# A softmax-attention layer and the FFN behind it run as one phase: no barrier between, FFN tensors on memory that attention frees, first FFN tiles inside attention's drain

## The chip, the cores and the metric

One Trainium2 chip, of which the program uses one core. The metric is the time of one execution on the device, in microseconds (us); the median of the runs counts. The program is one launch that does a whole two-layer model.

The engines are called as in the profile: PE (TensorE, matmuls and transposes), PEld (its weight loads), ACT (ScalarE), DVE (VectorE), POOL (GpSimd), SP (SyncE, which here only issues transfers). Each engine works through its own instructions in their order; between engines only semaphores make one wait for another.

## The reference, cut to what matters

The input x is 16 images of 512 rows and 256 columns, in float32. Layer 0 is softmax attention with 16 heads of 16 columns and a causal mask, then an FFN whose two weight matrices (256 x 1024 and 1024 x 256) are weighted sums over 32 low-rank products. Layer 1 is linear attention and a linear layer. Each of the four parts stands in the same frame:

```
h = _layernorm(x, axis=-1) * (1 + ca) + sa
x = x + ga * _L0_attn_ref(h, ...)
h = _layernorm(x, axis=-1) * (1 + cb) + sb
x = x + gb * _L0_ffn_ref(h, fc1_A, fc1_B, fc2_A, fc2_B, fc1_logits, fc2_logits)
...
def _L0_ffn_ref(x, ...):
    W1 = _compose_weight(fc1_logits, fc1_A, fc1_B)
    W2 = _compose_weight(fc2_logits, fc2_A, fc2_B)
    h = jax.nn.gelu(jnp.einsum('bsd,df->bsf', x, W1))
    return jnp.einsum('bsf,fd->bsd', h, W2)
```

The scales, shifts and gates (ca, sa, ga, ...) differ from image to image. The FFN of an image needs only that image's attention output.

## The kernel before, in words

The program has four phases, each a block in which every engine has its own list: `setup_phase` (weights of the FFN summed into memory outside the chip's SBUF, modulations, gates), `softmax_phase` (layer 0's attention), `ffn_phase`, and `tail_phase` (layer 1). A phase's tensors and semaphores belong to a `Memory`; when it closes, all engines meet in a barrier, the semaphores are cleared, and there is a second barrier. The image stream lies in DRAM between phases (`x_after0` after attention, `x_after1` after the FFN).

**Matmul precision.** A float32 operand is split in a rounded upper part (`_hi`) and the rest (`_lo`); each product is made of three matmuls, hi x hi, lo x hi and hi x lo (`PASSES`). So each tensor that goes into such a matmul costs an upper copy (ACT or DVE) and a subtraction (DVE).

**softmax_phase.** The loops run over images b; each image's body has 8 pairs of heads p and 5 steps u, so 40 slots. In a slot PE makes one bank of scores (`soft_nat`, from which DVE takes row maxima) for image b, and one bank of transposed scores (`soft_st`, on which ACT makes the exponential) for the pair of heads two pairs earlier. Everything else is put in by a hand-written table `SHARED` of (what, part, image offset, slot): transposes of the maxima (`mt`), of the normalised input (`hT`), q, k and v of the next image, the division of the values (`nrm`), the transpose of the attention output (`aT`) and the output matrix (`o`). POOL masks the exponentials. The values matmuls (`soft_pv`) stand at u = 2. SP copies the split q and k into the packed operand (`soft_pack`, function `fill`, 12 transfers for a group of four heads) and loads and stores the images. Body 16, behind the last image, only drains: the scores of pairs 6 and 7 of image 15, its values, `nrm`, `aT`, `o`, the gate, the addition (POOL) and the store.

**ffn_phase.** For each image 8 column tiles j: an up tile (six matmuls of 128 x 512, `ffn_up`, two banks), a gelu on ACT, a split in hi and lo on DVE, and a down tile (12 matmuls of 128 x 256, `ffn_down`) two tiles later. In between stand the norm of the next image (statistics on DVE, reciprocal root on POOL, `normalise` on ACT, `transpose` on PE, `modulate` on ACT, `split` on DVE) and the gate and addition of the last one. Image 0 has nobody to do its norm ahead of it: it and the split of the FFN's weights stand at the start of the phase, after the barrier.

The class `Norm` holds the norm with its tensors; `Stream` holds the x of all 16 images in SBUF for the FFN, `Weights` the four attention matrices in hi and lo. `next_norm` and `next_weights` are those of the tail, made at the end of the FFN. `bodies` unrolls the first two and last three bodies and loops over pairs of images between.

## Time and profile before

| | |
|---|---|
| median of 3 runs | 1998.3 us (1996.54 to 2000.91) |
| the profiled execution | 1999.43 us |
| its span, first to last instruction | 1997.6 us |
| PE busy | 1873.1 us, 94% |
| DVE, ACT, POOL busy | 70%, 53%, 27% |
| softmax phase, first to last matmul | 150.5 to 984.0 us |
| FFN, first up tile to last down tile | 1005.3 to 1382 us |
| mean granted TensorE clock | 0.97 |

A row of a timeline is the start, the duration, the engine and source line, what it writes and reads, how often, and in brackets how long the engine stood idle before it and what ended that. A row of a table of stretches gives, for each engine, its busy time and number of instructions, then the granted TensorE clock (1.00 is 2.4 GHz, 0.50 is 1.2 GHz), the share of the DMA engines and GB/s.

### The profile page before, as it was taken

The numbers are of one execution on the slowest core, as the hardware profiler recorded it, in microseconds if no ns is written. First come the engines' busy times: TensorE is split into PE (matmuls) and PEld (weight loads), VectorE is DVE, ScalarE is ACT, GpSimd is POOL, SyncE is SP. The second block draws the span as 40 slices with busy tenths as digits, with TensorE's granted clock in tenths as the row PEclk, the third lists the DMA queues.
The fourth block names the chain that finished last, engine by engine and source line by source line (L and its number), as shares of the span: only waits on it lengthen the run. The fifth ranks groups of instructions, "written<-read, shape, count | busy, mean of one in ns | idle before, by whom it ended". The sixth has DMA issues, their size and how long they took to land. (4 is left out here: it accounts for less than half of the span.)

```text
span 1997.6 us, 50078 instructions
## 1 busy us (share of the span) xinstructions
PE 1873.1 (94%) x16538; PEld 1517.6 (76%) x16538; DVE 1398.6 (70%) x4193; ACT 1068.5 (53%) x2005; POOL 545.8 (27%) x802
## 2 busy tenths in 40 slices
PE   7988999999999999999599999997899999999995
PEld 5776677676777677776389999996688888888885
DVE  5547888787878787877366666665576776777663
ACT  3534666666666566665343333332566657566562
POOL 0033222222222222222211112112134343433423
PEclk9997999999999999999889999998899999999998
DMA  8955454454545444444231111101202121111101
GB/s 215 234 139 91 89 100 98 96 99 92 99 95 98 96 97 95 97 90 79 95 120 43 42 42 42 56 28 40 78 26 70 36 68 34 38 64 34 58 26 46
DMA packets 72001, 159.09 MB, mean 80 GB/s; under 512 B 17869, under 2 KB 25510, under 8 KB 71078
## 3 DMA queue, kind: packets, MB, share of 16 engines
q1 hardware_dynamic: 69798, 156.82, 33.0%
q8 instruction: 57, 0.93, 0.2%
q14 instruction: 98, 0.80, 0.1%
q10 hardware_dynamic: 2048, 0.53, 0.1%
HBM read 79.10 MB, written 27.33 MB: 53 GB/s over the span
## 5 line engine op out<-in xcount | busy, mean ns | idle before, releaser
L594 DVE CUSTOM_DVE_ANT_0 soft_nat<-soft_nat,soft_neg_mask 128x512 f32<-128x512 f32 (+3 forms) x1024 | 480.0, 514 | 124.8 <-PE soft_nat L667 106.2
L521 ACT ACTIVATE soft_pT<-soft_st 128x512 f32<-128x512 f32 x640 | 374.8, 600 | 296.2 <-PE soft_st L682 282.3
L499 POOL TENSOR_SCALAR_AFFINE_SELECT soft_pT<-soft_pT 128x256 f32<-128x256 f32 (+1 forms) x384 | 177.8, 485 | 579.2 <-ACT soft_pT L521 541.4
L682 PE MATMUL soft_st<-soft_pack 97*128 97x512 f32 (+3 forms) x1024 | 296.4, 351 | 18.9 <-ACT soft_pT L521 9.2
L667 PE MATMUL soft_nat<-soft_pack 96*128 96x512 f32 (+3 forms) x1024 | 283.0, 338 | 9.2 <-DVE soft_mcol L594 5.0
L667 PEld LDWEIGHTS soft_nat<-soft_pack 96*128 96x128 f32 x1024 | 177.3, 193 | 62.9 <-issue 30.9
L682 PEld LDWEIGHTS soft_st<-soft_pack 97*128 97x128 f32 x1024 | 166.2, 191 | 55.3 <-ACT soft_pT L521 29.8
L1720 ACT ACTIVATE ffn_g<-ffn_up 128x512 f32<-128x512 f32 x128 | 76.7, 599 | 217.8 <-PE ffn_up L1782 217.0
L698 PE MATMUL soft_pv<-soft_pT,soft_vaug 128*32 128x512 f32 (+3 forms) x2048 | 168.6, 448 | 1.5 <-ACT soft_oT L536 1.5
L997 POOL TENSOR_SCALAR_AFFINE_SELECT lin_pT<-lin_pT 128x512 f32<-128x512 f32 x128 | 79.3, 641 | 240.2 <-ACT lin_pT L1023 240.0
L1797 PE MATMUL ffn_down<-ffn_w_hi,ffn_g_lo 128*128 128x256 f32 x512 | 144.8, 283 | 0.0
L1797 PE MATMUL ffn_down<-ffn_w_lo,ffn_g_hi 128*128 128x256 f32 x512 | 144.7, 283 | 0.0
L594 DVE DVE_READ_ACCUMULATOR2_ANT soft_mcol<- 128x1 f32 x1024 | 144.4, 141 | 0.0
L1797 PE MATMUL ffn_down<-ffn_w_hi,ffn_g_hi 128*128 128x256 f32 x512 | 144.2, 282 | 0.0
L698 PEld LDWEIGHTS soft_pv<-soft_pT,soft_vaug 128*32 128x32 f32 x2048 | 54.5, 110 | 103.0 <-issue 96.2
L1754 DVE CAST ffn_g_hi<-ffn_g 128x512 fp32r<-128x512 f32 x128 | 58.3, 456 | 101.4 <-ACT ffn_g L1720 101.3
L1134 DVE TENSOR_TENSOR lin_pT<-lin_st,lin_tri 128x512 f32<-128x512 f32 x128 | 82.0, 682 | 50.0 <-PE lin_st L1223 50.0
L1756 DVE TENSOR_TENSOR ffn_g_lo<-ffn_g,ffn_g_hi 128x512 fp32r<-128x512 f32 x128 | 103.3, 807 | 4.4
L1797 PEld LDWEIGHTS ffn_down<-ffn_w_hi,ffn_g_hi 128*128 128x128 f32 x512 | 97.6, 191 | 5.4
L1797 PEld LDWEIGHTS ffn_down<-ffn_w_lo,ffn_g_hi 128*128 128x128 f32 x512 | 97.6, 191 | 5.0
L1797 PEld LDWEIGHTS ffn_down<-ffn_w_hi,ffn_g_lo 128*128 128x128 f32 x512 | 97.6, 191 | 0.0
L1023 ACT ACTIVATE lin_pT<-lin_st 128x512 f32<-128x512 f32 x128 | 69.8, 600 | 42.6 <-PE lin_st L1223 42.5
(245 smaller groups left out, 4261.1 us busy)
## 6 DMA issues: line engine op xcount, KB each, us to landing
soft_pack<-soft_split SPq DMA_DIRECT2D x768, 64.0 KB, 2.4
set_raw<-in_ab SPq DMA_DIRECT2D x64, 320.0 KB, 15.5
soft_ln_x<-in_x SPq DMA_DIRECT2D x16, 512.0 KB, 3.6
soft_late<-in_x SPq DMA_DIRECT2D x16, 512.0 KB, 3.9
x_after<-soft_late SPq DMA_DIRECT2D x16, 512.0 KB, 2.7
ffn_x<-x_after SPq DMA_DIRECT2D x16, 512.0 KB, 4.1
x_after<-ffn_x SPq DMA_DIRECT2D x16, 512.0 KB, 2.9
lin_ln_x<-x_after SPq DMA_DIRECT2D x16, 512.0 KB, 4.1
```

Of the source, the lines that this page charges most:

```text
L499: e.affine_select(out=part, in_=part, pattern=[[0, part.shape[1]], [1, P]], compare_op=ALU.is_ge, fill=0.0, base=0, channel_multiplier=-1) ...
L521: e.activation(dst, bank[:], ACT.Exp, scale=float(HD) ** -0.5).then_inc(s[f"exp{i}_done"], 1)
L594: mm = e.tensor_tensor_reduce(bank[:, at:at + keys], bank[:, at:at + keys], neg_mask[:, S - keys:S], 1.0, LOWEST, ALU.add, ALU.max, cols[: ...
L667: mm = e.matmul(bank[:, at:at + keys], pack[0:MAX_ROW, 0, hd, P * t:P * t + P], pack[0:MAX_ROW, 1, hd, 0:keys], start=(i == 0), stop=True, ...
L682: mm = e.matmul(bank[:, at:at + S - P * t], pack[0:rows, 1, hd, P * t:P * t + P], pack[0:rows, 0, hd, P * t:S], start=True, stop=True, ski ...
L698: mm = e.matmul(pv[32 * hd:32 * hd + 32, P * j:S], vaug[par][:, j, 4 * G + hd, :], pT[G % 2][:, sl, at:at + S - P * j], start=(j == 0), st ...
L997: e.affine_select(out=rows, in_=rows, pattern=[[0, T], [1, P]], compare_op=ALU.is_ge, fill=0.0, base=0, channel_multiplier=-1).then_inc(s[ ...
L1023: e.activation(pT[part % 2][:, i, :], st[i][:], ACT.Copy).then_inc(s["copied_act"], 1)
L1134: e.tensor_tensor(pT[part % 2][:, i, :].rearrange("p (t x) -> p t x", t=T), st[i][:].rearrange("p (t x) -> p t x", t=T), tri[:].rearrange( ...
L1720: e.activation(g32[:, j % 2, :], up[j % 2][:], ACT.Gelu_apprx_tanh).then_inc(s["gelu_done"], 1)
L1756: e.tensor_tensor(g[1][:, j % RING, :], g32[:, j % 2, :], g[0][:, j % RING, :].bitcast(F32), ALU.subtract).then_inc(s["g_lo_done"], 1)
L1797: mm = e.matmul(bank[:, t % 2 * D:(t % 2 + 1) * D], g[z][:, j % RING, t * P:(t + 1) * P], w2[a][:, j, :], start=(i == 0 and j == 0 and t % ...
```

## The change

`ffn_phase` is gone. A class `Ffn` holds its tensors and its five engine lists, and `softmax_and_ffn_phase` calls `ffn.sync(e)`, `ffn.tensor(e)` and so on right behind the softmax bodies, in the same block. The barrier, the clearing of semaphores and the second barrier between the two are gone.

- **Tensors.** The FFN's w1 lies on `split`, its w2, g and the 16-image x on the space of `pack`, `vaug` and `pT0`, its banks are those of softmax (up on `st`, down on `nat` and `pv`, the transposes on `gen`), its gate lies on `pT1`, the gated product on `oT`. The norm's tensors and the attention weights are now one set (`NormTiles`, `parts`) for the three phases.
- **The first norm as a 17th element.** The norm of the FFN's image 0 takes the places that an image 16 of attention would have: statistics in body 14 (DVE), `normalise` in slots 32 to 35 (ACT), the two `hT` steps in slots 0 and 3 of body 15.
- **The FFN's weights.** The sums for w1 are loaded at the start of body 15 into the q and k weights' places, and split in slots 24 to 32; those for w2 are loaded in slot 25 into `vaug0` and split in the drain.
- **FFN tiles in the drain.** Up tiles 0, 1 and 2 of image 0 stand in slots 12, 17 and 23 of body 16, gelus 0 to 2 in slots 13, 21 and 25, down tile 0 in slot 29 ahead of the output matrix.

```diff
+                if at_end(b, n - 2):
+                    e.wait_ge(s["stored"], 16)
+                    e.wait_ge(norm.s["normed"], T * n)
+                    ffn.norm.load(e, 0)
+                if at_end(b, n - 1):
+                    e.wait_ge(s["qk_ready"], 4 * n)
+                    ffn.load_sums(e, 0)
                 for p in range(8):
+                    if p == 5 and at_end(b, n - 1):
+                        e.wait_ge(s["pv_ready"], 4 * (n - 1))
+                        ffn.load_sums(e, 1)
+                    if p == 3 and at_end(b, n):
+
+                        e.wait_ge(s["st_ready"], 40 * n)
+                        e.wait_ge(s["stored"], 16 * 2)
+                        ffn.res.load(e, 0, 0, 0)
+                        ffn.res.load(e, 1, 1, 0)
...
             store(n - 1)
-            e.wait_ge(s["stored"], 16 * n)
+            ffn.sync(e)
...
+                        if at_end(b, n - 1) and 5 * p + u in (24, 27):
+                            if u == 4:
+                                for G in range(4):
+                                    e.wait_ge(s[f"packed{G}"], PACKED * n)
+                            ffn.upper(e, 0, u // 4 ^ 1)
+                        if at_end(b, n) and 5 * p + u in (22, 23):
+                            if u == 2:
+                                e.wait_ge(s["pv_ready"], 4 * n)
+                            ffn.upper(e, 1, u - 2)
+                        if at_end(b, n) and 5 * p + u in (13, 21, 25):
+                            ffn.gelu(e, 0, {13: 0, 21: 1, 25: 2}[5 * p + u])
...
+                    if at_end(b, n - 1) and slot_ in (28, 32):
+                        ffn.lower(e, 0, (slot_ - 28) // 4)
+                    if at_end(b, n) and slot_ in (16, 22, 32):
+                        if slot_ == 16:
+                            e.wait_ge(s["pv_ready"], 4 * (n - 1) + 3)
+                        ffn.split(e, 0, {16: 0, 22: 1, 32: 2}[slot_])
+                    if at_end(b, n) and slot_ in (25, 26):
+                        ffn.lower(e, 1, slot_ - 25)
...
+                        if at_end(b, n):
+                            if 5 * p + u in (12, 17):
+                                e.wait_ge(s[f"exp{p - 2}_done"], 20 * n)
+                            if 5 * p + u in (12, 17, 23):
+                                ffn.up_tile(e, 0, {12: 0, 17: 1, 23: 2}[5 * p + u], 0)
+                            if 5 * p + u == 29:
+                                e.wait_ge(s["max_done"], 40 * n)
+                                ffn.down_tile(e, 0, 0, 0)
...
+    RING, EARLY_UP, EARLY_DOWN = 4, 3, 1
...
-            weights, norm = Weights(m, a["w_attn1"], by_parity=(2,)), Norm(m, mid[1], consts, *pair(1, 0), copies=1)
-            with Memory(nc, "ffn") as own:
-                ffn_phase(nc, own, n, mid[0], mid[1], summed, gates[1], consts, pair(0, 1), weights, norm)
```

PE's list at the end of softmax. Before, from the last values matmuls (`soft_pv`) on; `soft_gen` takes the shared steps, `soft_on` is the divided attention output:

```order
L698 MATMUL soft_pv<-soft_pT,soft_vaug 32x512 x4
L698 MATMUL soft_pv<-soft_pT,soft_vaug 32x128 x4
L711 MATMUL soft_gen<-top_ident,soft_oT 128x128 x4
L698 MATMUL soft_pv<-soft_pT,soft_vaug 32x384 x4
L698 MATMUL soft_pv<-soft_pT,soft_vaug 32x256 x4
L711 MATMUL soft_gen<-top_ident,soft_oT 128x128 x4
L741 MATMUL soft_gen<-top_ident,soft_on 128x128 x8
L750 MATMUL soft_gen<-soft_w_hi,soft_aT_hi 128x256 x2
```

The same stretch after the change; an up tile now writes `soft_st` and reads its weights from `soft_split`, a down tile writes `soft_nat`:

```order
L797 MATMUL soft_pv<-soft_pT,soft_vaug 32x128 x4
L1816 MATMUL soft_st<-top_ln_h_hi,soft_split 128x512 x4
L1816 MATMUL soft_st<-top_ln_h_lo,soft_split 128x512 x2
L810 MATMUL soft_gen<-top_ident,soft_oT 128x128 x4
L797 MATMUL soft_pv<-soft_pT,soft_vaug 32x384 x4
L797 MATMUL soft_pv<-soft_pT,soft_vaug 32x256 x4
L1816 MATMUL soft_st<-top_ln_h_hi,soft_split 128x512 x4
L1816 MATMUL soft_st<-top_ln_h_lo,soft_split 128x512 x2
L810 MATMUL soft_gen<-top_ident,soft_oT 128x128 x4
L1816 MATMUL soft_st<-top_ln_h_hi,soft_split 128x512 x4
L1816 MATMUL soft_st<-top_ln_h_lo,soft_split 128x512 x2
L843 MATMUL soft_gen<-top_ident,soft_on 128x128 x8
```

Three up tiles have come between the values, the two `nrm` transposes and the `aT` transposes; the twelve matmuls of down tile 0 follow behind the last row, and then the output matrix.

ACT's list in the drain after the change; `soft_g` is the gelu's output, `soft_ffn_w_hi` the upper part of w2:

```order
L598 ACTIVATE soft_oT<-soft_pv 128x512
L1795 ACT_TABLE_LOAD
L1795 ACTIVATE soft_g<-soft_st 128x512
L598 ACTIVATE soft_oT<-soft_pv 128x512
L1795 ACTIVATE soft_g<-soft_st 128x512
L1781 ACTIVATE soft_ffn_w_hi<-soft_vaug 128x1024 x2
L1795 ACTIVATE soft_g<-soft_st 128x512
L652 ACTIVATE soft_aT_hi<-soft_gen 128x512 x2
L231 ACTIVATE top_ln_n<-soft_ffn_x,soft_ffn_ln_nmr,soft_ffn_ln_rstd 128x256 x4
L1795 ACTIVATE soft_g<-soft_st 128x512 x3
```

Before, only the two copies to `soft_oT` and the two to `soft_aT_hi` stood here. The normalisation of image 1 (four rows in one, L231) stands ahead of gelu 3.

## Rows read from the trace of the kernel before

**Rows 1.** The page: busy share and granted clock in 40 slices.
```profile
PE   7988999999999999999599999997899999999995
...
PEclk9997999999999999999889999998899999999998
```

**Rows 2.** Stretches: bodies 14, 15, drain, gap, FFN's start, its second image.
```profile
866.20:915.90 49.70, 49.41 (x370) 36.37 (x370) 39.76 (x148) 30.71 (x62) 13.70 (x27) 1.00 0.48 89
915.90:960.80 44.90, 41.36 (x315) 27.99 (x313) 34.79 (x140) 26.58 (x54) 13.52 (x26) 1.00 0.30 64
960.80:984.00 23.20, 16.34 (x126) 10.50 (x124) 5.45 (x14) 8.68 (x17) 6.97 (x11) 0.93 0.16 52
984.00:1005.30 21.30, 1.97 (x9) 1.57 (x8) 7.15 (x18) 7.54 (x11) 2.48 (x3) 0.61 0.66 271
1005.30:1021.30 16.00, 15.96 (x85) 13.97 (x86) 10.20 (x24) 6.50 (x11) 1.52 (x2) 0.87 0.18 67
1021.30:1044.70 23.40, 23.40 (x154) 21.34 (x153) 15.14 (x33) 8.21 (x14) 4.03 (x4) 1.00 0.28 86
```

**Rows 3.** Timeline of PE, the drain and the start of the FFN.
```profile
970.52 1.28 PE L698 MATMUL soft_pv<-soft_pT,soft_vaug 128*32 128x512 f32 x16 [1.52 <-ACT soft_oT L536]
...
975.94 1.06 PE L741 MATMUL soft_gen<-top_ident,soft_on 128*128 128x128 f32 x8 [0.90 <-DVE soft_on L630]
978.67 0.77 PE L750 MATMUL soft_gen<-soft_w_hi,soft_aT_hi 128*128 128x256 f32 x2 [1.67 <-DVE soft_aT_lo L636]
...
983.61 0.39 PE L750 MATMUL soft_gen<-soft_w_hi,soft_aT_lo 128*128 128x256 f32 x2
999.87 1.97 PE L231 MATMUL ffn_hT<-top_ident,ffn_ln_n 128*128 128x128 f32 x8 [15.87 <-ACT ffn_ln_n L225]
1005.34 1.22 PE L1782 MATMUL ffn_up<-ffn_ln_h_hi,ffn_w_hi 128*128 128x512 f32 x2 [3.50 <-DVE ffn_ln_h_lo L259]
```

**Rows 4.** Timeline of PE in the FFN, from up tile 5 on.
```profile
1018.46 0.63 PE L1782 MATMUL ffn_up<-ffn_ln_h_hi,ffn_w_hi 128*128 128x512 f32 x2
...
1019.85 0.28 PE L1797 MATMUL ffn_down<-ffn_w_hi,ffn_g_hi 128*128 128x256 f32 x1
...
1021.28 1.03 PE L231 MATMUL ffn_hT<-top_ident,ffn_ln_n 128*128 128x128 f32 x8
```

**Rows 5.** Timeline of ACT, drain and start of the FFN.
```profile
973.67 0.60 ACT L536 ACTIVATE soft_oT<-soft_pv 128x512 f32<-128x512 f32 x1 [3.29 <-PE soft_pv L698]
...
997.75 2.07 ACT L225 ACTIVATE ffn_ln_n<-ffn_x,ffn_ln_nmr,ffn_ln_rstd 128x256 f32<-128x256 f32 x4 [20.06 <-POOL ffn_ln_nmr L213]
999.73 1.99 ACT L1708 ACTIVATE ffn_w_hi<-ffn_x 128x1024 fp32r<-128x1024 f32 x2
...
1004.96 1.28 ACT L1720 ACT_TABLE_LOAD   x1
```

**Rows 6.** Timeline of DVE, the same.
```profile
994.13 1.41 DVE L195 BATCH_NORM_STATS2 ffn_ln_stats<-ffn_x 128x6 f32<-128x256 f32 x4 [9.40 <-DMA ffn_x<-x_after]
...
1000.80 2.36 DVE L1742 TENSOR_TENSOR ffn_w_lo<-ffn_x,ffn_w_hi 128x1024 fp32r<-128x1024 f32 x2 [4.46 <-ACT ffn_w_hi L1708]
1003.08 0.42 DVE L257 CAST ffn_ln_h_hi<-ffn_ln_h 128x512 fp32r<-128x512 f32 x1
1003.53 0.69 DVE L259 TENSOR_TENSOR ffn_ln_h_lo<-ffn_ln_h,ffn_ln_h_hi 128x512 fp32r<-128x512 f32 x1
```

**Rows 7.** Timeline of SP's transfers, from body 15 to the FFN.
```profile
932.68 8.20 SPq L425 DMA_DIRECT2D soft_pack<-soft_split  x12
...
990.23 0.35 SPq L130 DMA_DIRECT2D ffn_x<-x_after  x1
```

**Rows 8.** Waits of PE in body 15 (total, times, longest).
```profile
PE soft_st L682 <- DMA soft_pack<-soft_mrow: 2.3, 4, 0.8
```

**Rows 9.** Timeline of ACT in body 15, behind the exponential of slot 24.
```profile
943.50 1.78 ACT L521 ACTIVATE soft_pT<-soft_st 128x512 f32<-128x512 f32 x3 [0.90 <-PE soft_st L682]
```

**Rows 10.** The page's DMA issues: engine, count, KB each, us to landing.
```profile
soft_pack<-soft_split SPq DMA_DIRECT2D x768, 64.0 KB, 2.4
```

More of the change, by code:

```diff
@@ L170, in __init__ @@
         self.minus_mean = m.sb(f"{name}_minus_mean", [P, T])
-        self.n = m.sb(f"{name}_n", [P, T, D])
-        self.h32 = m.sb(f"{name}_h32", [P, C, S])
-        self.h = [[m.sb(f"{name}_h{i}_{part}", [P, C, S], F32R) for part in ("hi", "lo")] for i in range(copies)]
         self.s = {}
@@ L190, in statistics @@
         if t == 0:
-            if self.loads:
+            if self.loads and not (self.stream and not (isinstance(b, int) and b == 0)):
                 e.wait_ge(self.s["x_loaded"], 16 * (b + 1))
@@ L295, in split, with softmax_and_ffn_phase @@
             self.split_piece(e, stage, i)
-def softmax_phase(nc, m, n, x_in, x_out, weights, norm, gates, consts, late, sums_stored):
+def softmax_and_ffn_phase(nc, m, n, x_in, x_mid, x_out, weights, norm, gates, gates1, consts, late, summed, sums_stored,
+                          mods1, tiles, next_weights, next_norm):
     k = consts
     wt = weights.parts
-    pack = m.sb("pack", [P, 2, HEADS, S], F32R)
     split = m.sb("split", [P, 4, C, S], F32R)
@@ L341, in softmax_phase, with live, read @@
             "aT": (s["aT_lo_done"], C), "o": (s["gated_done"], 2), "mt": (s["mrow_done"], 8)}
+    def live(what, bb):
+        return valid(bb, n + 1) if what == "hT" else valid(bb, n)
+    def read(what, part, bb):
+        if what == "hT" and isinstance(bb, int) and bb == n:
+            return ffn.norm.s["h32_done"], part + 1
+        sem, per = READ[what]
+        return sem, per * bb + part + 1
     ACT_STEPS = {"mt": (("mt", 0),), "hT": (("hT", 1),), "v": (("v", 1),), "aT": (("aT", 1),),
@@ L363, in bank_free @@
             what, part, off, _ = SHARED[at]
-            if valid(body + off, n):
-                sem, per = READ[what]
-                e.wait_ge(sem, per * (body + off) + part + 1)
+            if live(what, body + off):
+                e.wait_ge(*read(what, part, body + off))
                 return
@@ L382, in due @@
                 bb = b + off - (at + later) // SLOTS
-                if (at + later) % SLOTS == slot_ and valid(bb, n):
+                if (at + later) % SLOTS == slot_ and live(what, bb):
                     yield step, part, bb, bank_of(j)
@@ L400, in head, with at_end, flat @@
         return 2 * p + gi
+    def at_end(b, k):
+        return isinstance(b, int) and b == k
+    def flat(tile, names):
+        axes = " ".join(names)
+        return tile[:].rearrange(f"p {axes} -> p ({axes})")
+    ffn = Ffn(m, n, x_mid, x_out, summed, gates1, consts, mods1, next_weights, next_norm, tiles, s,
+              w1=[split[:, 2 * z:2 * z + 2].rearrange("p a c s -> p (a c s)").rearrange("p (c f) -> p c f", c=C) for z in range(2)],
+              w2=[w2[z][:] for z in range(2)],
+              raw=[[wt[i][:, 0:2].rearrange("p a c d -> p (a c d)").bitcast(F32) for i in range(2)],
+                   [flat(vaug[0], "thx")[:, 1024 * i:1024 * i + 1024] for i in range(2)]],
+              stage=flat(late, "itd"),
+              x=x[:], g=[g[z][:] for z in range(2)],
+              gate=flat(pT[1], "ax")[:, 0:n * D].rearrange("p (b d) -> p b d", b=n),
+              gated=flat(oT, "as").rearrange("p (t d) -> p t d", t=T), h1=aT,
+              up=st, down=[[nat[0], nat[1]], [nat[2], pv]], hT=gen)
     with nc.Block() as block:
@@ L486, in body @@
                         norm.rsqrt(e, b + 2)
+                    if p == 5 and at_end(b, n - 2):
+                        ffn.norm.rsqrt(e, 0)
                     bp, q = pair_of(b, p)
@@ L713, in shared @@
                 if what == "hT":
-                    norm.transpose(e, bb, part, bank)
+                    if at_end(bb, n):
+                        ffn.norm.transpose(e, 0, part, bank)
+                    else:
+                        norm.transpose(e, bb, part, bank)
                 if what == "qk":
@@ L1838, in pair @@
             return mods[layer][:, 2 * which + 1], mods[layer][:, 2 * which]
+        parts = [top.sb(f"w_{part}", [P, 4, C, D], F32R) for part in ("hi", "lo")]
+        tiles = NormTiles(top, "ln")
+        next_weights = Weights(top, "lin", a["w_attn1"], parts, by_parity=(2,))
+        next_norm = Norm(top, mid[1], consts, *pair(1, 0), tiles, name="lin_ln")
         with Memory(nc, "soft") as m:
-            weights, norm = Weights(m, a["w_attn0"]), Norm(m, a["x"], consts, *pair(0, 0), copies=1)
+            weights, norm = Weights(m, "soft", a["w_attn0"], parts), Norm(m, a["x"], consts, *pair(0, 0), tiles)
             late = m.sb("late", [P, 2, T, D])
```

413 lines of the change are left out of this document (229 added, 184 removed).

## The prediction

> **What bounds the kernel now.** I read the page first. PE is at 9 tenths or more in most slices, and the fraction is lost in a few: the setup, and three seams between phases. The seam of this change is the slice with a 5, and the granted clock falls with it [rows 1]. The table of stretches takes that slice apart [rows 2]: bodies 14 and 15 of softmax have PE busy for 49.41 of 49.70 and 41.36 of 44.90 us; the drain for 16.34 of 23.20 at a granted clock of 0.93; the gap behind it for 1.97 of 21.30; then the FFN starts, PE without a pause but at a mean clock of 0.87, until it is at 23.40 of 23.40 at 1.00. So from the FFN's first up tile PE sets the time, and ahead of it the chain of norm, barrier and loads does. Every microsecond by which PE comes earlier to a given place in the FFN is a microsecond of the end, since from that place on PE's list is the same and it never waits.
>
> As that place I take the transposes of the FFN's image 1, which stand behind up tile 5 and down tile 3 of image 0: 1021.28 us before [rows 4]. The rest is to find when PE reaches them after the change.
>
> **What the gap consists of.** Attention's last matmul of the output matrix starts at 983.61 and ends at 984.0 [rows 3]. Gate, addition, store and barrier last until the next phase's first load is issued at 990.23 [rows 7]; statistics start at 994.13 when it has landed [rows 6], the transposes at 999.87, and the first up tile at 1005.34, behind the split of h, which itself stands behind w1's subtractions (2.36 us) on DVE [rows 3, 6]. That is 21.3 us. All of it that belongs to image 0's norm and to w1 moves into bodies 14 and 15; the store, the barrier and the loads no longer lie on PE's path. From 1005.34 to 1021.28 PE takes 15.94 us. At the full clock the same work takes less: an up tile lasts from 1018.46 to 1019.85, 1.39 us, and a down tile from there to 1021.28, 1.43 us [rows 4]; six and four of them make 8.34 + 5.72 = 14.1 us. The slow clock behind the gap thus costs 1.9 us.
>
> **The drain, worked out anew.** Durations are those of the rows; PE's order is that of the second piece of its list.
> - Values of the last group, first half: 970.52, done at 971.75 [rows 3]. Up tile 0 follows, until 973.1. Its inputs were made in body 15, its bank is free since the last exponentials.
> - The `nrm` transposes (four, 0.6, as eight take 1.03 [rows 4]) until 973.7, values second half (1.25) until 975.0, up tile 1 until 976.4.
> - ACT: table load (1.28 [rows 5]) from 970.4, under cover of its 3.29 us idle; gelu 0 until 973.7; the copy of `soft_pv`, 973.67 before, now starts at 975.0, 1.35 us later, since it waits for the values behind up tile 0; gelu 1 from 976.4 to 977.0; w2's two uppers (1.99 [rows 5]) until 979.0; gelu 2 until 979.6; the two `aT` copies until 980.8.
> - PE: last `nrm` transposes 976.4 to 977.0, up tile 2 until 978.4.
> - DVE: split of gelu 1 (1.1, as 0.42 + 0.69 for h [rows 6]) until 978.15, reciprocal and product (the hop from `nrm` to `aT` transposes, 0.90 of PE's idle at 975.94 [rows 3], holds them; 0.7) until 978.9, w2's subtractions (2.36) until 981.3, `aT` subtractions (two of 0.69 [rows 6]) until 982.6, split of gelu 2 until 983.7.
> - PE: `aT` transposes 978.9 to 980.0, idle 1.35 until w2 is there, down tile 0 from 981.3 to 982.8, output matrix first half (1.4 at the full clock) until 984.2, idle 0.7 for the gated product, second half until 986.4.
>
> So attention ends 2.4 us later than its 984.0, but three up tiles and one down tile (5.6 us) are done. From 986.4: up 3, down 1, up 4, down 2 take until 992.0. Up tile 5 must wait for gelu 3, and that stands on ACT behind the normalisation of image 1. Its chain is now the late one: gated product until 987.1, statistics on DVE and reciprocal root on POOL as for image 0 in the old trace, where 3.6 us lie between the start of the statistics at 994.13 and that of normalise at 997.75 [rows 5, 6], until 990.7, normalise (2.07 [rows 5]) until 992.8, gelu 3 until 993.4. PE idles 1.4 us. Up tile 5 and down tile 3 end at 996.2. Against 1021.28 that is **25.1 us** earlier.
>
> **What bodies 14 and 15 pay.** These are not shown by the trace in the new mixture, so they get bounds.
> - Body 14 gets statistics (1.41 us of DVE and some small ones [rows 6]) and normalise (2.07 of ACT [rows 5]), on engines busy for 39.76 and 30.71 of 49.70 [rows 2]. Bound: 0 to 2. Bodies 12 and 13 carry the same work. I take 0.3.
> - Body 15 gets 8 transposes on PE (1.03 [rows 4], on a PE with 3.5 us idle), two modulations and two uppers on ACT (1.3 + 2.0), two splits and two subtractions on DVE (2.2 + 2.4, onto 34.79 of 44.90). Lower bound 0; upper bound all three engines' added work in series, 8.9. I take the transposes in full, 1.0, since PE is nearest to full.
> - ACT's first upper waits until the last of the 12 transfers of `fill` is in. Their issues run from 932.68 to 940.88 [rows 7]; the last issue starts at about 940.3 and lands 2.4 us later [rows 10], at 942.7 to 943.2. ACT reaches the place at 942.6, where its 0.90 us of idle begins, behind the exponential of slot 24 [rows 9]; 943.2 + 1.0 puts the next exponential at 944.2 instead of 943.50. Behind it PE's transposed scores wait. I take 0.5.
> - The two loads of 1 MB (w1 at the start, w2 in slot 25) run beside ACT's small transfers of the row maxima, for which PE already waits 2.3 us in 4 pieces in this body [rows 8]. Bound: 0, or one more such wait for each of the pairs behind a load, at twice the longest 0.8: 3.2. I take 0.7.
>
> Together 2.5 us, with bounds of 0 and 14.
>
> The Trainium skill speaks against the change here: its page "DMA: Bandwidth & Descriptors", section "Issuing engines are not separate DMA queues", says that transfers started by different engines end up on the same 16 DMA engines and interleave. By it the bulk loads of SP do slow the small ones of ACT, however early they are issued; the waits for row maxima are the place in this trace to which it applies, and the term above is of that kind.
>
> **Elsewhere.** The barrier between FFN and tail stays; it now clears more semaphores. The two softmax bodies' loop, the FFN's loop and the tail issue the same work. I cost these at 0 to 0.3 and take 0.2. In the FFN the gate's load and image 2 are issued behind attention's last store, at about 989; the first is needed when image 0 is gated, some 20 us later, the second in body 1, at about 1002, so both are hidden; without cover each would cost its landing, 4 us.
>
> **The sum.** 25.1 - 2.5 - 0.2 = 22.4 us. The profiled execution took 1999.43 for a span of 1997.6, so it would take 1977.0. It lies 1.1 above the median of the runs shown, so the median would be **1976 us**.
>
> **The rivals.**
> - *The drain stays slow* (chance 0.19). PE's clock fell to the half in the old drain: eight transposes at 975.94 took 1.06 us, as at full clock, but two matmuls of the output matrix at 978.67 took 0.77, against 0.39 at 983.61 [rows 3]. Ahead of it stood three idle pieces. The new drain keeps two pieces of 1.35 and 0.7 and the one of 1.5 at its start. If the clock falls at 980 and comes back only in the FFN, down 0, the output matrix and the next tiles (some 5 us of work) cost double, and with the bounds of body 15 nearer their middle (5 instead of 2.5) the gain is 22.4 - 5 - 2.5 = 14.9: 1983.4 us. For it speaks the old drain; against it that up tiles fill its idle pieces.
> - *More than counted* (0.07). If bodies 14 and 15 hide everything and image 1's chain is shorter, the 2.5 and the 1.4 come back: 1972 us.
> - *Slower* (0.03). The FFN's tensors lie on softmax's, and x, g, gate and gated product have new places and banks. If this made an image's 23.40 us longer, by a bank or buffer that comes free later, it would be paid 15 times: from 1.5 us an image on it eats the gain, and at 2 us the kernel takes 2006. Against it: PE never waits in that stretch and DVE and ACT are busy for only 15.14 and 8.21 of 23.40 [rows 2], so a delay would first have to use up their slack.
> - *No gain* (0.02). The head only moves: the norm of image 1, with its load behind attention's store, would be what the FFN waits for in place of image 0's. Then the store at about 988.5 and again 4 us of load and 11 us from statistics to the up tile bring PE to its old place. The order of SP's transfers speaks against it: images 0 and 1 are loaded ahead of the last store.
>
> The forecast itself, a gain of 19 to 25.5 us, has 0.69.
>
> **Range and chances.** The forecast's own range is 1972.5 to 1979.5. The larger gain lies at its lower edge and the slow drain above it, so 8 times in 10 the time should be within 1971.5 and 1983.0. Changes under 0.2%, 4 us, can't be told from none in this kernel. Faster than that 0.95, within it 0.02, slower 0.03.
>
> **What would show it.** PE's first up tile should start about 974 (with 2.5 us from bodies 14 and 15), directly behind the values, and the transposes of image 1 about 999. The idle slice should be gone from PE's row and the clock should stay at 1.00 through the seam. Body 14 should be as long as before and body 15 some 2 us longer. PE should wait once, about 1.4 us, for gelu 3 ahead of up tile 5, and not behind it. The FFN's images should keep 23.4 us. The prediction would be wrong if body 15 grew by more than 5 us, if the clock fell in the drain, or if PE waited for down tile 0's weights for longer than the 1.35 us above.

## The result, and the profile after

The changed kernel takes a median of **1976.9 us** (1968.2 to 1977.4, 4 runs), the kernel before 1997.5 beside it (1996.5 to 2000.9): a ratio of **0.988, interval 0.9855 to 0.9907**. The prediction was 1976 with a range of 1971.5 to 1983, and the chances put 0.95 on faster. The profiled execution took 1977.43 for a span of 1975.6, against 1999.43 and 1997.6.

The page of the changed kernel, busy share and granted clock in 40 slices:

```profile
span 1975.6 us, 50062 instructions
...
PE   7988999999999999999899999996999999999995
...
PEclk9997999999999999999999999998999999999998
```

The slice with the 5 is gone, and so is the dip of the clock to 8 in it [rows 1]. In its place stands an 8. The table of stretches shows what it holds: body 14, body 15, the drain to the end of the output matrix, the rest of the FFN's image 0, and its image 1.

```profile
864.50:914.10 49.60, 49.40 (x371) 36.26 (x369) 41.33 (x158) 32.51 (x66) 14.87 (x29) 1.00 0.53 108
914.10:963.60 49.50, 44.26 (x320) 29.36 (x319) 38.73 (x146) 29.88 (x58) 13.67 (x26) 0.97 0.34 81
963.60:989.98 26.38, 20.92 (x159) 14.39 (x159) 10.71 (x22) 13.53 (x23) 7.36 (x12) 1.00 0.28 86
989.98:999.94 9.96, 8.75 (x57) 7.76 (x56) 5.36 (x17) 3.63 (x7) 2.51 (x3) 1.00 0.67 257
999.94:1023.40 23.46, 23.46 (x155) 21.35 (x154) 15.21 (x33) 8.19 (x14) 4.04 (x4) 1.00 0.40 142
```

Against [rows 2]: body 14 is as long as before, with 1.6 and 1.8 us more of DVE and ACT in it. Body 15 is 49.5 instead of 44.9, and its mean clock 0.97 instead of 1.00. The drain is 26.4 long instead of 23.2, at clock 1.00 instead of 0.93. The gap of 21.3 us with 1.97 of PE is gone.

So that all kernels can be compared, I cut each trace at the same instructions: the first and the last bank of scores (`soft_nat`) of body 15, the FFN's first up tile, and the transposes of its image 1. In us:

| | length of body 15 | PE busy in it | falls of the clock in it | last `soft_nat` to up tile 0 | last `soft_nat` to the transposes | last up tile of the FFN to the end |
|---|---|---|---|---|---|---|
| before | 44.5 | 41.1 | 0 | 45.0 | 60.95 | 620.2 |
| before, second profile | 44.8 | 41.0 | 0 | 43.8 | 60.0 | 620.2 |
| changed | 49.5 | 44.4 | 1 | 11.4 | 36.4 | 618.9 |
| changed, second profile | 51.8 | 45.5 | 2 | 11.4 | 36.4 | 618.7 |
| no early tiles | 48.9 | 44.5 | 1 | 23.0 | 37.1 | 618.6 |
| norm behind, no early tiles | 49.8 | 45.6 | 1, long | 35.6 | 52.2 | 623.6 |
| wait at the seam | 49.3 | 44.3 | 1 | 11.4 | 43.0 | 619.4 |
| no loads of w1 and w2 | 46.6 | 42.7 | 0 | 11.4 | 36.4 | 618.6 |
| w1's split cut | 48.1 | 43.6 | 1 | 11.4 | 38.0 | 618.2 |
| better order | 49.3 | 44.2 | 1 | 11.4 | 32.4 | 623.4 |
| w1 in pieces | 47.1 | 42.5 | 0 | 11.4 | 36.4 | 620.9 |
| better order, second profile | 46.8 | 42.5 | 0 | 11.4 | 32.4 | 618.8 |
| better order and pieces | 50.6 | 45.1 | 2 | 11.4 | 32.4 | 618.7 |

A fall is a stretch of body 15 in which the granted clock is at 1.2 GHz.

The 22.0 us between the two spans of the first profiles: 24.5 come back between the last `soft_nat` and the transposes (60.95 against 36.41), and body 15 gives up 5.0 of them. 1.8 more lie ahead of body 15, where the change issues nothing of its own until body 14, which is no longer or shorter. The FFN's loop gives up 0.7, and what stands behind the FFN gains 1.3.

The drain went as it was worked out, only 3.2 us later (up tile 0 at 974.95, not 971.75): body 15 is 5.0 longer and starts 1.8 sooner. PE's timeline of the changed kernel; these are its up tile 0, every idle piece from there to the transposes, and the transposes:

```profile
974.95 1.20 PE L1816 MATMUL soft_st<-top_ln_h_hi,soft_split 128*128 128x512 f32 x4
...
982.44 1.06 PE L843 MATMUL soft_gen<-top_ident,soft_on 128*128 128x128 f32 x8 [0.76 <-DVE soft_on L728]
...
984.70 0.35 PE L1834 MATMUL soft_nat<-soft_ffn_w_hi,soft_ffn_g_hi 128*128 128x256 f32 x1 [1.20 <-DVE soft_ffn_w_lo L1787]
...
988.51 0.50 PE L852 MATMUL soft_gen<-top_w_hi,soft_aT_hi 128*128 128x256 f32 x2 [0.78 <-DVE soft_late L742]
...
997.00 1.20 PE L1816 MATMUL soft_st<-top_ln_h_hi,soft_split 128*128 128x512 f32 x4 [1.21 <-ACT soft_g L1795]
...
999.94 1.04 PE L237 MATMUL soft_gen<-top_ident,top_ln_n 128*128 128x128 f32 x8
```

The names: `soft_st` is here the up tile's bank, `top_ln_h_hi` image 0's h, `soft_ffn_w_lo` w2's lower part, `soft_late` the gated product, `soft_g` gelu 3. PE waits 1.20 us for w2 (1.35 was worked out), 0.78 for the gated product (0.7), 1.21 for gelu 3 (1.4), and 0.76 ahead of the `aT` transposes (0.5, from 978.4 to 978.9 in the working).

In body 15 the trace shows what was not counted. PE's timeline, two places:

```profile
916.02 0.51 PE L781 MATMUL soft_st<-soft_pack 97*128 97x512 f32 x1 [1.56 <-DMA soft_pack<-soft_mrow]
...
938.15 0.50 PE L781 MATMUL soft_st<-soft_pack 97*128 97x512 f32 x1 [1.49 <-DMA soft_pack<-soft_mrow]
...
939.98 2.36 PE L797 MATMUL soft_pv<-soft_pT,soft_vaug 128*32 128x512 f32 x16
942.27 0.80 PE L766 MATMUL soft_nat<-soft_pack 96*128 96x384 f32 x2
...
946.62 0.50 PE L781 MATMUL soft_st<-soft_pack 97*128 97x512 f32 x1 [0.40 <-ACT soft_pT L583]
```

Two waits of 1.5 us for row maxima, where the longest before was 0.8 [rows 8] (1.1 in its second profile). And behind the second one 16 values matmuls take 2.36 us; the same 16 at 970.52 before took 1.28 [rows 3]. The windows around it show why, a clock that falls to the half for 3.4 us and then comes back:

```profile
936.30:939.90 3.60, 2.12 (x11) 1.18 (x9) 2.61 (x15) 1.93 (x5) 1.36 (x3) 1.00 0.54 93
939.90:943.30 3.40, 3.40 (x21) 1.71 (x21) 0.74 (x4) 1.02 (x3) 0.00 (x0) 0.50 0.62 111
943.30:946.60 3.30, 2.93 (x16) 2.07 (x16) 2.58 (x11) 2.65 (x5) 1.40 (x3) 1.00 0.90 297
```

PE was busy for 2.12 of the 3.60 us ahead of the fall, then for all of 3.40 at 1.2 GHz, then at 2.4 GHz again.

### The profile page after: what moved, and what is told of

Read it like the earlier page. It is cut to its first block and busy times, and to the rows that moved or that the text cites. A ratio compares the mean times of both kernels' runs of the same rounds, so it can differ in the third digit from the quotient of the medians.

```text
span 1975.6 us, 50062 instructions
## 1 busy us (share of the span) xinstructions
PE 1870.4 (95%) x16538; PEld 1514.4 (77%) x16538; DVE 1397.6 (71%) x4193; ACT 1067.3 (54%) x2005; POOL 545.0 (28%) x802
## 5 line engine op out<-in xcount | busy, mean ns | idle before, releaser
L1795 ACT ACTIVATE soft_g<-soft_st 128x512 f32<-128x512 f32 x128 | 76.3, 597 | 214.3 <-PE soft_st L1816 214.0
L1802 DVE CAST soft_ffn_g_hi<-soft_g 128x512 fp32r<-128x512 f32 x128 | 58.3, 456 | 103.1 <-ACT soft_g L1795 103.0
L1834 PE MATMUL soft_nat<-soft_ffn_w_hi,soft_ffn_g_hi 128*128 128x256 f32 x384 | 108.3, 282 | 1.2 <-DVE soft_ffn_w_lo L1787 1.2
L1834 PE MATMUL soft_nat<-soft_ffn_w_hi,soft_ffn_g_lo 128*128 128x256 f32 x384 | 108.4, 282 | 0.0
L1834 PE MATMUL soft_nat<-soft_ffn_w_lo,soft_ffn_g_hi 128*128 128x256 f32 x384 | 108.3, 282 | 0.0
L1804 DVE TENSOR_TENSOR soft_ffn_g_lo<-soft_g,soft_ffn_g_hi 128x512 fp32r<-128x512 f32 x128 | 103.2, 806 | 4.4
L1139 ACT ACTIVATE lin_oT<-lin_pv 128x512 f32<-128x512 f32 x64 | 37.9, 592 | 97.8 <-PE lin_pv L1369 97.8
L217 POOL TENSOR_TENSOR soft_ffn_ln_rstd<-soft_ffn_ln_veps,top_minus_half 128x4 f32<-128x4 f32 x16 | 18.5, 1158 | 230.1 <-DVE soft_ffn_ln_veps L213 230.1
L1834 PEld LDWEIGHTS soft_nat<-soft_ffn_w_hi,soft_ffn_g_hi 128*128 128x128 f32 x384 | 72.9, 190 | 6.8 <-issue 1.4
```

Of the source, the lines that this page charges most:

```text
L1795: e.activation(self.g32[:, j % 2, :], self.up[j % 2][:], ACT.Gelu_apprx_tanh).then_inc(s["gelu_done"], 1)
L1804: e.tensor_tensor(g[1][:, r, :], self.g32[:, j % 2, :], g[0][:, r, :].bitcast(F32), ALU.subtract).then_inc(s["g_lo_done"], 1)
L1834: mm = e.matmul(bank[:, t % 2 * D:(t % 2 + 1) * D], self.g[z][:, j % self.RING, t * P:(t + 1) * P], self.w[1][a][:, j, :], start=(i == 0 a ...
```

## The experiments

All ratios are to the kernel before, run beside on the same chip, with a 95% interval in brackets. The first five repeat the two kernels and take the change apart.

**The kernels again.** The changed one (no edit):

> The changed kernel unchanged, to see how steady the stages of its profile are. If body 15's longer time (49.5 us against 44.5) is made by the change, it is 48 to 50 again; if most of it was the one fall of PE's clock at 940 us and such falls come by chance, it is 46 to 48. From the start of body 15 to the transposes of image 1 it took 85.9 us (105.4 before the change).

Measured: 1976.7 us, ratio 0.9898 [0.9882, 0.9914]. Its second profile has the stretch behind body 15 equal to 0.03 us and what stands behind the FFN to 0.2, but body 15 is 51.8 instead of 49.5, and the clock falls twice in it:

```profile
924.90:928.60 3.70, 3.70 (x24) 2.33 (x17) 2.04 (x10) 1.02 (x3) 0.00 (x0) 0.54 0.00 1
942.00:945.60 3.60, 3.60 (x22) 1.82 (x21) 0.95 (x5) 1.12 (x4) 0.00 (x0) 0.53 0.60 116
```

And the one before (no edit):

> The kernel before, profiled once more, to see how steady its body 15 is. If its 44.5 us belongs to the kernel it is 44 to 46 again, with PE's clock at the full level through the body; if the fall of the clock that all five changed kernels show there comes by chance, it may show here too, with 46 to 48 us.

Measured: 1997.1, ratio 1.001 [0.9997, 1.0023]; body 15 takes 44.8 us again and its clock stays at 1.00. So in neither profile of the old kernel does the clock fall in body 15. Its drain, though, is not the same: the fall at the output matrix [rows 3] is missing, and the whole drain runs at full clock:

```profile
957.00:980.70 23.70, 15.64 (x130) 9.85 (x129) 6.13 (x15) 8.67 (x17) 7.87 (x13) 1.00 0.15 51
```

So the old drain's fall comes in one profile and not in the other. Against this profile the stretch gives 23.6 us (60.0 against 36.4), not 24.5.

**No early tiles.** No FFN tile runs in the drain; the norm as a 17th element stays, and no barrier.

```
-    RING, EARLY_UP, EARLY_DOWN = 4, 3, 1
+    RING, EARLY_UP, EARLY_DOWN = 4, 0, 0
```

(and gelus, splits and tiles 0 to 2 taken from attention's slots; `ffn.vector` starts behind the last values.)

> The changed kernel without FFN tiles in attention's drain: the three up tiles, three gelus and splits and down tile 0 stand behind attention. Theory A (my sum): attention ends 2.9 us earlier, but PE then has 5.6 us more to do behind it and no longer stalls 1.2 us for gelu 3, so the transposes of image 1 come 1.2 to 1.5 us later; 0.07% slower. Rival B (the clock): without tiles in the drain PE's clock falls there, and the output matrix and the first FFN tiles run at 1.2 GHz, 4 to 6 us later, 0.2 to 0.3%.

Measured: 1975.6, ratio 0.9893 [0.9879, 0.9907]; to the transposes 37.1 instead of 36.4. The clock did not fall in this drain either, though PE idles for a third of it:

```profile
962.50:985.50 23.00, 15.40 (x131) 9.81 (x130) 7.62 (x16) 11.86 (x20) 7.43 (x12) 1.00 0.28 98
985.50:999.60 14.10, 14.10 (x87) 12.39 (x86) 8.52 (x23) 5.45 (x10) 3.32 (x3) 1.00 0.67 261
```

The early tiles are worth 0.7 us in the stretch and nothing that the times can tell. Without them attention ends 3.5 us sooner (its last output matmul 23.2 us behind the last `soft_nat`, not 26.7), image 1's norm starts sooner with it, and PE's tile work, once begun, no longer waits.

**The norm behind.** As no early tiles, and image 0's norm stands behind attention again, by all engines' lists; still no barrier, and w1 still loaded and split in body 15.

```
-        return valid(bb, n + 1) if what == "hT" else valid(bb, n)
+        return valid(bb, n)
...
+            ffn.norm.rsqrt(e, 0)
             ffn.gpsimd(e)
...
+            ffn.norm.all_statistics(e, 0)
...
+            for c in range(C):
+                ffn.norm.split(e, 0, c, 0)
             ffn.vector(e)
...
+            for c in range(C):
+                ffn.norm.transpose(e, 0, c, gen[c])
             ffn.tensor(e)
```

> As the one without early tiles, and also the norm of the FFN's image 0 is done behind attention instead of as a 17th element; no barrier. Theory A (the norm's chain is the larger half of the old gap): against the kernel without early tiles the first up tile comes 9 to 10 us later and the clock costs 2 more, 10 to 12 us in all, less the 1 to 2 us that bodies 14 and 15 get back. Rival C (the barrier, the store and the loads were most of the gap): only 3 to 5 us slower.

Measured: 1993.5, ratio **0.9986 [0.9976, 0.9997]**, 18 us slower than no early tiles; 15.1 of them lie between the last `soft_nat` and the transposes. Most of the gain of the change hangs on this one piece. PE's timeline has two idle pieces in place of one, and the windows show the clock down from the drain into the FFN:

```profile
992.85 1.94 PE L237 MATMUL soft_gen<-top_ident,top_ln_n 128*128 128x128 f32 x8 [6.57 <-ACT top_ln_n L231]
...
997.16 2.07 PE L1812 MATMUL soft_st<-top_ln_h_hi,soft_split 128*128 128x512 f32 x4 [2.37 <-DVE top_ln_h_lo L265]
```

```profile
961.50:992.80 31.30, 17.19 (x130) 11.21 (x129) 10.23 (x27) 12.66 (x23) 9.94 (x15) 0.83 0.32 114
992.80:1013.70 20.90, 18.48 (x92) 15.93 (x93) 10.25 (x26) 8.29 (x13) 1.21 (x2) 0.77 0.28 114
```

Up tile 0 comes 12.65 us later, and the work from there to the transposes takes 2.4 longer at the lower clock (16.55 against 14.1). Body 15 is 0.9 longer, and this profile also took 5.0 us more behind the FFN (618.6 against 623.6), a place that comes back below. What the seam gives here, 8.8 us (60.95 against 52.15), body 15 takes back with 5.3: that is why lifting the barrier without the norm is worth so little.

**A wait at the seam.** The changed kernel with its early tiles, but every engine waits for attention's last store ahead of the rest of the FFN.

```
+            e.wait_ge(s["stored"], 16 * n)
             ffn.tensor(e)
```

(the same ahead of `ffn.gpsimd`, `ffn.scalar`, `ffn.vector`.)

> The changed kernel with the early tiles, but PE, ACT, DVE and POOL wait for attention's last store to land before they go on with the FFN, which is what the barrier made them do (its own 1.4 us of signals is left out). Theory A: PE waits about 5 us at up tile 3, the clock falls for 1 to 2 us of cost, the stall for gelu 3 goes away; image 1's transposes come about 5 us later, 0.25% slower. Rival C: the barrier was most of the gain, 10 us or more.

Measured: 1985.4, ratio 0.9938 [0.9926, 0.995], 8.7 us slower than the changed kernel; 6.6 in the stretch. The wait was 5 us and the clock fell behind it, both as expected; but the fall cost more than the 1 to 2 us put down for it:

```profile
997.25 2.07 PE L1820 MATMUL soft_st<-top_ln_h_hi,soft_split 128*128 128x512 f32 x4 [5.06 <-DMA x_after<-soft_late]
```

```profile
997.20:1002.60 5.40, 5.35 (x19) 4.77 (x20) 2.02 (x10) 1.63 (x4) 1.22 (x2) 0.50 1.04 429
1002.60:1008.60 6.00, 6.00 (x38) 5.42 (x38) 2.88 (x6) 2.13 (x4) 0.00 (x0) 0.94 0.31 122
```

5.4 us at the half clock cost about 2.7, and the 0.94 of the next row some 0.3 more; the wait for gelu 3, 1.2, is gone in exchange: 5.1 + 3.0 - 1.2 = 6.9, against 6.6 measured. So with the norm ahead, the store that the barrier made all engines wait for is worth 8.7 us, and not the 3 us that the barrier is worth with the norm behind. Of the profile's 9.1 us, 2.2 lie ahead of body 15.

**Body 15: loads or added work?** It grew by 4.4 to 7.3 us in the first five profiles of kernels that carry its new work. Two theories: SP's two loads of 512 KB each delay ACT's small transfers of row maxima, or ACT and DVE with w1's split are late for PE. The first leaves the loads out (the FFN's weights are then wrong):

```
-                    ffn.load_sums(e, 0)
...
-                        ffn.load_sums(e, 1)
...
-        e.wait_ge(self.s[f"sums_loaded{f}"], 32)
```

> The changed kernel without the loads of the FFN's summed weights (two of 512 KB at the start of body 15, two in its slot 25); what is split in their place is old data, so the FFN's weights are wrong. Theory D (the loads hold up the small transfers of the row maxima, and PE's longer waits for these make its clock fall): body 15 takes 45.5 to 47 us instead of 48.9 to 51.8, with no wait of more than 1 us and no fall of the clock; 2 to 4 us faster in all. Rival E (the added work of ACT and DVE is what lengthens the body): it stays at 49 to 50.

Measured: 1974.5, ratio 0.9895 [0.9873, 0.9916]; body 15 takes 46.6, as the first theory said, but a wait of more than 1 us, which it excluded, is still there. The second splits 8 of w1's 1024 columns (w1 is then wrong), with all loads in place:

```
+        k = 8 if f == 0 else 1024
+        e.activation(self.half(self.w[f][0], i)[:, 0:k], self.raw[f][i][:, 0:k], ACT.Copy).then_inc(self.s["w_hi_done"], 1)
```

(and the same in `lower`.)

> The changed kernel with the split of w1 in body 15 done on 8 columns instead of 1024 in each of its four operations, so 2.0 us less work of ACT and 2.4 of DVE; most of w1 is not made. Theory D: body 15 stays at 49 to 50 us, less the 0.4 that PE waits for the exponential behind the first upper. Rival E: it falls to 46 or 47.

Measured: 1977.2, ratio 0.9902 [0.988, 0.9924]; body 15 takes 48.1, between what the two theories said (49 to 50, 46 or 47). The waits of PE in body 15, of the changed kernel and then without the loads (engine, tile, what it waits for: total, times, longest):

```profile
PE soft_st L781 <- DMA soft_pack<-soft_mrow: 3.7, 4, 1.6
```

```profile
PE soft_st L779 <- DMA soft_pack<-soft_mrow: 2.2, 3, 1.4
```

So 2.9 us less without the loads and 1.4 less without the split. But the two are not of one kind: without the loads the clock does not fall in the body, without the split it falls once, as in the changed kernel. The first wait, 1.56 at 916.02, is for a transfer of maxima that ACT issued at 911.47, behind two loads that SP had issued just ahead:

```profile
909.74 0.33 SPq L1776 DMA_DIRECT2D top_w_hi<-summed  x1
910.11 0.73 SPq L1776 DMA_DIRECT2D top_w_lo<-summed  x1
```

Without them this wait isn't there. The loads don't make it alone, though: the kernel with the norm behind has the same two loads at the same place, and its first wait is 0.23 us. Nor is any of its waits for maxima in body 15 over 0.7:

```profile
PE soft_st L777 <- DMA soft_pack<-soft_mrow: 2.5, 5, 0.7
```

So there is a third candidate that the two experiments leave in place: image 0's norm in bodies 14 and 15. The wait in the middle of body 15 is 1.3 to 1.7 us long in all ten profiles with that norm there, with the loads or without, and at most 0.7 in the one without it (0.8 and 1.1 in the kernel before). How the norm's steps delay the maxima no run here separates.

And the clock can fall without a long wait for maxima: it did with the norm behind, for 10.2 us, with a wait for maxima of 0.44 us ahead of its start and one of 1.14 for an exponential across it:

```profile
940.90:951.10 10.20, 9.81 (x43) 6.92 (x43) 5.44 (x20) 5.84 (x12) 1.64 (x3) 0.50 0.16 62
```

In the run without loads the wait of 1.4 in the middle of the body is there (929.00 to 932.40, PE busy 1.97 of 3.40), and the clock stayed:

```profile
929.00:932.40 3.40, 1.97 (x18) 1.44 (x11) 2.28 (x10) 1.09 (x2) 1.36 (x3) 1.00 0.70 146
932.40:935.80 3.40, 3.40 (x28) 1.99 (x28) 1.52 (x6) 2.17 (x5) 0.00 (x0) 1.00 0.56 93
```

**w1 in pieces.** Eight loads of 256 columns, two behind each third transfer of `fill`, instead of two large ones at the body's start.

```
+                        for k in (2 * i, 2 * i + 1):
+                            ffn.load_piece(e, k)
```

> The changed kernel with w1's sums loaded in 8 pieces of 128 KB, two behind each third transfer of the first group that body 15 packs, in place of two of 512 KB ahead of them. Theory D: no small transfer of row maxima has more than a piece or two ahead of it, the first wait of 1.5 us in body 15 falls under 0.8, the clock stays up, and the body takes 46 to 47.5 us; 2 to 3 us faster. Rival F (the amount of data counts, not its place): 49 again.

Measured: 1975.1, ratio 0.9888 [0.9872, 0.9905]; body 15 takes 47.1, the first wait is gone, the clock does not fall. The wait in the middle is still 1.7. 2 to 3 us were expected; the times, 1.6 below the changed kernel's, don't tell. The last run below shows that the clock isn't kept up by the pieces.

**A better order in the drain.** Four up tiles in it, down tile 0 between the two halves of the output matrix, w2's subtractions spread, image 1's normalise behind gelu 3 instead of ahead of it.

```
-                        if at_end(b, n) and 5 * p + u in (13, 21, 25):
-                            ffn.gelu(e, 0, {13: 0, 21: 1, 25: 2}[5 * p + u])
+                        if at_end(b, n) and 5 * p + u in (13, 21, 31, 32):
+                            ffn.gelu(e, 0, {13: 0, 21: 1, 31: 2, 32: 3}[5 * p + u])
...
-                            if 5 * p + u == 29:
+                            if 5 * p + u == 34:
...
-                if j == 2 and valid(b + 1, n):
+                if j == (4 if isinstance(b, int) and b == 0 else 2) and valid(b + 1, n):
```

> The changed kernel with the drain put in another order. A fourth up tile covers the wait for the attention output's lower part; down tile 0 goes between the two halves of the output matrix; the last division goes ahead of the split of gelu 1 on DVE, one w2 subtraction behind the lower parts; and image 1's normalisation goes behind gelu 3. My theory: PE's idle pieces of 0.76, 1.20, 0.78 and 1.21 us shrink to about 1 us in sum, so the last scores matmul to image 1's transposes takes 33.5 us instead of 36.4, 0.15% faster. Rival: the chain of attention's output moves back as far as tiles are put ahead of it, as with the first three tiles, which gained nothing that the times show; under 1 us.

Measured: 1976.4, ratio 0.9897 [0.9875, 0.9919]. In the stretch it does what it was made for, 32.4 instead of 36.4 (33.5 was expected), and PE has one idle piece of 0.64 left between 980 and 1003:

```profile
983.74 0.48 PE L852 MATMUL soft_gen<-top_w_hi,soft_aT_hi 128*128 128x256 f32 x2 [0.64 <-DVE soft_aT_lo L734]
```

The profile lost it again behind the FFN, in code that the two share. There PE waits twice for 7.8 us between FFN and tail in both, the clock is low around these waits, and here it was low for longer than in the changed kernel. First the changed kernel, then this one:

```profile
1350.00:1400.00 50.00, 33.69 (x269) 27.41 (x268) 20.64 (x47) 13.68 (x23) 10.82 (x20) 0.80 0.13 41
```

```profile
1350.00:1400.00 50.00, 32.95 (x240) 25.54 (x238) 19.45 (x43) 13.02 (x23) 11.86 (x22) 0.69 0.12 41
```

To tell this from the order's doing, once more:

> The kernel with the other drain once more. Its profile had the last scores matmul to image 1's transposes 4.0 us shorter, but the stretch behind the FFN's last up tile 4.5 us longer (623.4 against 618.9), with the clock low for 30.7 us there instead of 20.5, and its times were the changed kernel's. If the long low clock behind the FFN comes by chance, the profile shows 618 to 620 and the median is 1971 to 1974; if it belongs to the kernel, 623 again and 1976.

Measured: 1969.4, ratio **0.9868 [0.9851, 0.9885]**; the same 32.4, 618.8 behind the FFN, and body 15 at 46.8 with its clock at 1.00, although w1 is loaded here in two large pieces:

```profile
911.90:958.90 47.00, 42.61 (x321) 28.71 (x320) 38.73 (x146) 29.91 (x58) 13.86 (x27) 1.00 0.35 85
```

Over both sets of runs the better order has a median of 1972.4 in 10 runs, the changed kernel 1976.7 in 9; their ranges overlap nearly wholly (1968.3 to 1980.9, 1968.2 to 1981.8), and the two sets of the better order differ by 7 us. The 4 us are what the stretch shows, in all its three profiles.

**Better order and pieces:**

> Both edits together. Both gains add: 4.0 us in the drain and 2 to 3 in body 15, so 1970 to 1971 by the stages, and up to 4.7 more where the clock is low for longer behind the FFN.

Measured: 1969.5, ratio 0.9859 [0.9842, 0.9875], no different from the better order alone. Beside the kernel with the pieces and the old order, run with it, these are the times that best show that the order pays: 1966.9 to 1972.8 against 1973.2 to 1976.3, 5.6 us between the medians. Body 15 takes 50.6, with two falls of the clock: the pieces don't keep it up.

## Why the prediction was right, and where it was not

- **The drain and the gap, 25.1 us: right.** From the last `soft_nat` to the transposes 35.9 us were worked out (996.2 - 960.33) and 36.4 measured; the gain was 24.5 us, or 23.6 against the second profile of the kernel before. The four idle pieces stand where they were put, none off by more than 0.3 us.
- **Which part of it pays** wasn't said in the prediction, and behind it I had it wrong: I took the norm for 10 to 12 us and the early tiles for 1.2 to 1.5. It is 15.1 for the norm, of which 2.4 is the clock, and 0.7 for the tiles. To lift the barrier and load w1 early, with the norm behind, is worth 3 us (0.14%). The parts don't stand alone, though: with the norm ahead the wait for the last store is worth 8.7, and without the norm in bodies 14 and 15 early tiles would have nothing to work on.
- **The clock at 1.00 through the seam: right**, and the 1.9 us for the slow clock of the old start too: with no early tiles the same work, up tile 0 to the transposes, takes 14.1 us at 1.00 (37.07 - 22.95), the 14.1 that was worked out. The rival of a slow drain didn't come about in either profile of the changed kernel, and no early tiles shows that up tiles in the idle pieces weren't what kept it out: that drain idles for 7.6 of 23.0 us at 1.00. But it can come about: with w1's split cut the drain's code is unchanged, and there the clock did fall, behind the waits of 0.76 and 1.20, in one of the five profiles of this drain, as it does in one of two of the old drain; the stretch took 38.0 instead of 36.4, a third of the 5 us that the rival put down:

```profile
983.80:987.30 3.50, 3.50 (x17) 3.50 (x18) 2.07 (x4) 0.00 (x0) 0.00 (x0) 0.51 0.36 149
```

- **Body 14, 0.3: right in that it is small**, 49.5 against 49.7, so nothing was paid.
- **Body 15, 2.2 of the 2.5: the step that was mis-sized.** It grew by 5.0 and 7.3 us in two profiles. What the term left out is a clock that falls in body 15 itself. Of the 5.0, 1.7 are idle time of PE (1.2 was counted), 1.5 its added work (1.0 counted: where the clock doesn't fall, PE is busy for 42.5 to 42.7 us instead of 41.0), and 1.8 are the same work at the lower clock (44.4), for which nothing was counted. Sorted by falls, body 15 takes: none, 46.6, 46.8 and 47.1 (no loads, better order's second, pieces); one, 48.1 to 49.8 (five short and one long fall); two, 50.6 and 51.8. With none it grew by about 2.2 (46.8 - 44.6), what was counted. A profile with a fall more is longer by some 2.4; 3.4 us at the half clock can cost 1.7 of these, and the rest is idle time that comes with the fall, as its cause or behind it, which these runs can't separate. Within the groups, loads left out or not is worth 0.2 to 0.5 us (46.6 against 46.8 and 47.1), w1's split about 1 (48.1 against 48.9 to 49.8). The slow clock was looked for in the drain, where PE idled before, and not in the body whose slack the change uses up. The sentence that the prediction would be wrong if body 15 grew by more than 5 us was met by the second profile; the total held because of the next point.
- **What made up for it was luck, not foresight.** 1.8 us ahead of body 15 are chance: in the profiles body 15 starts anywhere from 909.8 to 916.2 behind nearly the same code, and in the second pair of profiles the changed kernel reaches it 1.7 later, not sooner; there the spans differ by 15.7 us only. The medians differ by 20.6 and, in the second set of runs, 19.7, where 22.4 was forecast. The 1.3 behind the FFN come in both pairs (620.2 against 618.7 and 618.9) and go with the clock: around the two waits there its mean over 50 us is 0.73 in both profiles of the kernel before (the row below is of the first) and 0.80 in both of the changed one. W1 in pieces has 0.73 too, and takes 620.9.

```profile
1380.00:1430.00 50.00, 32.43 (x297) 25.00 (x300) 20.95 (x52) 16.44 (x28) 14.77 (x26) 0.73 0.12 41
```

With the true size of body 15 (2.8 more), of the drain (0.5) and of the FFN's images (0.7) and nothing else, the sum would have given 1980 instead of 1976.
- **Loads beside ACT's small transfers, 0.7: right in kind.** The waits for maxima went from 2.3 to 3.7 us, 1.4 more, and without the loads to 2.2. The Trainium skill ("DMA: Bandwidth & Descriptors", section "Issuing engines are not separate DMA queues") says that transfers started by different engines run on the same 16 DMA engines and interleave there. The runs agree with it: the first wait of 1.56, for a transfer of ACT behind loads issued by SP at 909.74 and 910.11, is gone without the loads and in pieces. How much they delay it varies: the better order's second profile, with the same loads, has 0.44 there, and with the norm behind it is 0.23.
- **ACT waits for `fill`, 0.5: the size by luck.** PE does wait 0.40 at 946.62 for an exponential, but in this profile ACT doesn't wait for `fill`: its first upper starts right behind the exponential before it, as the row has no idle time, and the upper's own 1.05 us hold up the next one. With w1's split cut this wait of PE is gone. ACT does wait for `fill` with the norm behind (0.92) and in pieces (0.29).

```profile
945.04 1.05 ACT L1781 ACTIVATE soft_split<-top_w_hi 128x1024 fp32r<-128x1024 f32 x1
```

- **Image pitch, 23.4: right within 0.05.** It is 23.47 instead of 23.42, over the loop 0.7 us, and I don't know why; the rival that it might grow by 1.5 didn't come about.

What stays open is what decides whether the clock falls in body 15. It fell in 8 of 11 profiles with the change's work in it and in none of 2 without; PE busy for 2.12 of 3.60 us stood ahead of a fall in one trace, 1.97 of 3.40 ahead of none in another. So neither the loads, nor the longest gap, nor the busy share alone decides it; how far the fall comes by chance isn't shown.

## What to carry to other kernels

When a barrier between two phases is lifted, the gain is in the first work behind it that doesn't depend on the last work ahead of it: here the norm of image 0 gave 18 us (15.1 in the stretch), the early tiles nothing that shows. What the barrier itself costs depends on that: 3 us with the norm behind it, while a wait for the last store cost 8.7 once the norm stood ahead. Work that is moved into a body with 3.5 us of idle PE in 45, as here, can cost more than its own length, through the clock; price such a body with a fall of the clock in it. And look at the order of lists behind the seam once the first profile is there: here 4 us lay in it, the four idle pieces of 0.76, 1.20, 0.78 and 1.21 us together, of which gelu 3 behind normalise was one.

## What the runs showed of the hardware

- A short idle time can cost twice. In body 15 gaps of no more than 1.7 us in PE stood ahead of 3.4 us at 1.2 GHz; such a fall costs 1.7 us of PE's work, and a body with one more of them is longer by some 2.4. 5.1 us of wait at the seam cost about 3 more at 1.2 GHz behind it. Whether the same code falls varies from profile to profile: the old drain's did in one profile of two, the new drain's in one of five, body 15's of the better order in one of two.
- What stands behind the FFN, hardly changed between these kernels, takes 618.2 to 620.9 us in eleven profiles and 623.4 and 623.6 in two. The two waits ahead of which PE has nothing to do there are as long (7.8 us; the first stands ahead of this row of the changed kernel), but the windows of 1350 to 1400 above give a mean clock of 0.80 for the changed kernel and 0.69 for the better order's first profile: (1 - 0.80) x 100 = 20 us at the half clock against 31. So 11 us more of it came with 4.5 us more of time.

```profile
1369.28 1.19 PE L1390 MATMUL lin_gen<-top_ln_h_hi,top_w_hi 128*128 128x512 f32 x2 [7.80 <-PEq L67]
```

- It follows that a single profile of this kernel is good to some 5 us in its span. A stretch cut between two instructions repeats within 0.05 us where the clock falls in neither (36.41 and 36.38; 32.43 and 32.41), and differs by 1 to 2 us where it falls in one: 38.0 against 36.4 for the drain, 49.5 against 51.8 for body 15.
